# Graph attention on one core: the third group's widest tile gathers into the adjacency's buffers

## The edit

Tile 27 no longer takes slots of the ring. Its 18 slots lie in the buffers of the adjacency (integers, and part of the bf16 ones), which are free once the third group's lists are made; its fetches have a semaphore of their own and wait for the lists alone. They stand two in each step from step 17 to 24 and one in step 25, ahead of that step's other fetches. The tiles behind it (28 to 31) go on in the ring where tile 26 ended, and their fetches are listed as if tile 27 had none.

```diff
+    WIDE = FIRST[-1] + ORDER[-1].index(0)
     ring_at, ring_after, gathers, gather_step = [], [], [], []
+    end = 0
     for n in range(T):
-        at = ring_at[-1] + cap[n - 1] + 2 if n else 0
-        if at + cap[n] + 2 > RU:
-            at = 0
+        at = 0 if n == WIDE or end + cap[n] + 2 > RU else end
         ring_at.append(at)
-        held = [m for m in range(n) if ring_at[m] < at + cap[n] + 2 and at < ring_at[m] + cap[m] + 2]
-        ring_after.append(max(held, default=-1))
+        held = [m for m in range(n) if m != WIDE and ring_at[m] < at + cap[n] + 2 and at < ring_at[m] + cap[m] + 2]
+        ring_after.append(-1 if n == WIDE else max(held, default=-1))
...
+        if n != WIDE:
+            end = at + cap[n] + 2
...
-    for n in range(T):
+    for n in (n for n in range(T) if n != WIDE):
         for i in range(-1, cap[n]):
             last = max(last, n - 4, min(n - 2, ring_after[n] + 1), LISTED[group_of[n]])
             while 4 <= last < n - 2 and len(fetches.get(last, ())) >= (ODD_STEP if last % 2 else EVEN_STEP):
                 last += 1
             fetches.setdefault(last, []).append((n, i))
+
+    for i in range(-1, cap[WIDE]):
+        step = LISTED[-1] + (i + 1) // 2
+        at = sum(m == WIDE for m, _ in fetches.setdefault(step, []))
+        fetches[step].insert(at, (WIDE, i))
...
-        adj_i_sb = sb("adj_i_sb", [P, AB, HALF], i32)
-        adj_b_sb = sb("adj_b_sb", [P, BB, HALF], bf16)
+        adj_area = sb("adj_area", [P, AB * HALF + BB * HALF // 2])
+        adj_i_sb = adj_area[:, 0:AB * HALF].bitcast(i32).rearrange("p (b n) -> p b n", b=AB)
+        adj_b_sb = adj_area[:, AB * HALF:].bitcast(bf16).rearrange("p (b n) -> p b n", b=BB)
+        wide = adj_area[:, 0:(cap[WIDE] + 2) * 2 * D].rearrange("p (u n) -> p u n", n=2 * D)
...
+        def room(n):
+            return wide if n == WIDE else ring[:, ring_at[n]:ring_at[n] + cap[n] + 2, :]
+        def fetched(n):
+            return (wide_in, 16 * (cap[n] + 1)) if n == WIDE else (rows_in[n % GB], gathers[n])
...
                 if i < 0:
                     pool.wait_ge(rec_made, group_of[n] + 1)
-                    wait(pool, ctx_ready, max(ring_after[n], n - GB) + 1)
-                    wait(pool, x_kept, max(ring_after[n], n - GB) + 1)
+                    if n != WIDE:
+                        free = max(ring_after[n], n - GB)
+                        wait(pool, ctx_ready, free + 1)
+                        wait(pool, x_kept, free + 1)
```

More of the change, by code:

```diff
@@ L61, in graph_attention_kernel @@
     GB = 6
+    WIDE = FIRST[-1] + ORDER[-1].index(0)
     ring_at, ring_after, gathers, gather_step = [], [], [], []
+    end = 0
     for n in range(T):
-        at = ring_at[-1] + cap[n - 1] + 2 if n else 0
-        if at + cap[n] + 2 > RU:
-            at = 0
+        at = 0 if n == WIDE or end + cap[n] + 2 > RU else end
         ring_at.append(at)
-        held = [m for m in range(n) if ring_at[m] < at + cap[n] + 2 and at < ring_at[m] + cap[m] + 2]
-        ring_after.append(max(held, default=-1))
-        gathers.append((gathers[n - GB] if n >= GB else 0) + 16 * (cap[n] + 1))
+        held = [m for m in range(n) if m != WIDE and ring_at[m] < at + cap[n] + 2 and at < ring_at[m] + cap[m] + 2]
+        ring_after.append(-1 if n == WIDE else max(held, default=-1))
+        gathers.append((gathers[n - GB] if n >= GB and n - GB != WIDE else gathers[n - 2 * GB] if n >= 2 * GB else 0)
+                       + 16 * (cap[n] + 1))
+        if n != WIDE:
+            end = at + cap[n] + 2
         free = ring_after[n] + 1
@@ L282, in graph_attention_kernel @@
         rows_in = [sem(f"rows_in{b}") for b in range(GB)]
+        wide_in = sem("wide_in")
         x_kept = sem("x_kept")
@@ L534, in fetch @@
             def fetch(n, i):
-                s, u = sorted_at[n], ring_at[n]
+                s, to, signal = sorted_at[n], room(n), fetched(n)[0]
                 if i < 0:
                     pool.wait_ge(rec_made, group_of[n] + 1)
-                    wait(pool, ctx_ready, max(ring_after[n], n - GB) + 1)
-                    wait(pool, x_kept, max(ring_after[n], n - GB) + 1)
-                    pool.indirect_dma_start(ring[:, u:u + 2, :].rearrange("p u n -> p (u n)"), None, rec_dram,
+                    if n != WIDE:
+                        free = max(ring_after[n], n - GB)
+                        wait(pool, ctx_ready, free + 1)
+                        wait(pool, x_kept, free + 1)
+                    pool.indirect_dma_start(to[:, 0:2, :].rearrange("p u n -> p (u n)"), None, rec_dram,
                                             bass.IndirectOffsetOnAxis(rec[:, s, S:S + 1], 0),
-                                            bounds_check=N - 1, oob_is_err=False).then_inc(rows_in[n % GB], 16)
+                                            bounds_check=N - 1, oob_is_err=False).then_inc(signal, 16)
                 else:
-                    pool.indirect_dma_start(ring[:, u + 2 + i, :], None, kv_rows,
+                    pool.indirect_dma_start(to[:, 2 + i, :], None, kv_rows,
                                             bass.IndirectOffsetOnAxis(rec[:, s, i:i + 1], 0),
-                                            bounds_check=2 * N - 1, oob_is_err=False).then_inc(rows_in[n % GB], 16)
+                                            bounds_check=2 * N - 1, oob_is_err=False).then_inc(signal, 16)
             def inverse_root(w):
@@ L610, in keep_x @@
             def keep_x(n):
-                act.wait_ge(rows_in[n % GB], gathers[n])
+                act.wait_ge(*fetched(n))
                 wait(act, squared[0], n - 3)
-                nc.scalar.activation(x_res[:, n % 4, :], ring[:, ring_at[n], 0:D], ACT.Copy).then_inc(x_kept, 1)
+                nc.scalar.activation(x_res[:, n % 4, :], room(n)[:, 0, 0:D], ACT.Copy).then_inc(x_kept, 1)
             def weigh(n):
@@ L952, in score_rows @@
             def score_rows(n):
[L954 to L957, removed]
+                s, c = sorted_at[n], cap[n]
+                keys = room(n)[:, 1:c + 2, 0:D]
+                dve.wait_ge(*fetched(n))
+                link(nc.vector.tensor_tensor(keys, keys, room(n)[:, 0, D:2 * D].unsqueeze(1).to_broadcast([P, c + 1, D]), ALU.mult))
                 link(nc.vector.tensor_reduce(score[:, 0:c + 1, :], keys.rearrange("p c (h d) -> p c h d", h=H), AX.X, ALU.add))
@@ L968, in sum_values @@
             def sum_values(n):
-                u, c = ring_at[n], cap[n]
+                c = cap[n]
                 w = weight[n % 2][:, 0:c + 1, :]
-                values = ring[:, u + 1:u + c + 2, D:2 * D]
+                values = room(n)[:, 1:c + 2, D:2 * D]
                 by_head = values.rearrange("p c (h d) -> p c h d", h=H)
```

## The program it belongs to

```python
mask = adj.astype(jnp.float32) + jnp.eye(n, dtype=jnp.float32)
q = (h @ Wq.T + bq).reshape(n, N_HEADS, D_K)      # k and v alike
scores = jnp.einsum('nhd,mhd->hnm', q, k) / jnp.sqrt(jnp.float32(D_K))
scores = jnp.where(mask[None, :, :] == 0, jnp.float32(-1000000000.0), scores)
attn = jax.nn.softmax(scores, axis=-1)
ctx = jnp.einsum('hnm,mhd->nhd', attn, v).reshape(n, D_MODEL)
h1 = _layer_norm(h + ctx @ Wo.T + bo, ln1_g, ln1_b)
ff = jax.nn.relu(h1 @ W1.T + b1) @ W2.T + b2
return _layer_norm(h1 + ff, ln2_g, ln2_b)
```

## Baseline

| | |
|---|---|
| median of 3 runs | 668.24 us (666.99 to 669.42) |
| profiled execution | 669.35 us, span 667.6 us |
| TensorE busy | 513.3 us (77%) |
| VectorE busy | 480.8 us (72%) |
| ScalarE busy | 319.8 us (48%) |
| GpSimd busy | 362.8 us (54%) |
| 172 fetches of neighbours | 207.2 us on GpSimd, 1205 ns each |
| chain that ended last | DVE 46%, PE 23%, DMA 10%, issue 9%, POOL 7% |

### Profiler output for the unedited kernel

How to read it: one execution, slowest core, us unless ns; L and a number is a source line. 1 busy time by engine, 2 the same in 40 slices (tenths; PEclk the granted TensorE clock), 3 DMA queues, 4 the chain that set the end, 5 groups by cost and what they waited for, 6 DMA issues and landing times.

```text
span 667.6 us, 8453 instructions
## 1 busy us (share of the span) xinstructions
PE 513.3 (77%) x2354; PEld 390.6 (59%) x2354; DVE 480.8 (72%) x1150; ACT 319.8 (48%) x673; POOL 362.8 (54%) x389
## 2 busy tenths in 40 slices
PE   2899999806554379885969688999999776899990
PEld 1556655504332267663757567777787565787880
DVE  7565547639798978999849998999765979851112
ACT  1433443415664345764683431565655542646541
POOL 6412212157724558563774188788888888531123
PEclk9999999867856688897997888999999987999995
DMA  7999999999999656876882045445552354300001
GB/s 245 374 402 415 411 411 414 399 402 340 413 410 386 247 169 237 303 279 216 332 238 73 7 129 161 139 132 156 179 163 83 89 157 123 103 17 17 17 18 48
DMA packets 49136, 147.78 MB, mean 221 GB/s; under 512 B 13054, under 2 KB 24076, under 8 KB 40896
## 3 DMA queue, kind: packets, MB, share of 16 engines
q0 software_dynamic: 23792, 71.94, 32.1%
q1 hardware_dynamic: 25296, 75.26, 29.8%
HBM read 141.32 MB, written 20.97 MB: 243 GB/s over the span
## 4 chain that ended last, share of the span: by engine, by line
DVE 46%; PE 23%; DMA 10%; issue 9%; POOL 7%; ACT 3%; SPq 1%; POOLq 1%; DVEq 0%; ACTq 0%
DMA adj_i_sb<-in_adj 7%; DVE score L958 7%; DVE ring L957 7%; DVE ring L977 6%; PE bank L1258 5%; PE bank L1244 5%; DVE ring L981 4%; POOL ring L544 4%; PE bank L1135 3%; PE bank L1153 3%; PE bank L1183 2%; DVE words_left L802 2%; DMA ring<-rec_scratch,rec 1%; DVE words L806 1%; PE bank L1137 1%
## 5 line engine op out<-in xcount | busy, mean ns | idle before, releaser
L544 POOL DMA_INDIRECT ring<-rec_scratch,rec x172 | 207.2, 1205 | 52.2 <-issue 51.9
L604 ACT ACTIVATE adj_b_sb<-adj_i_sb 128x2048 bf16<-128x2048 int32 x64 | 121.9, 1906 | 94.2 <-DMA adj_i_sb<-in_adj 90.3
L1244 PE MATMUL bank<-h1T,w_sb 128*128 128x256 f32 x512 | 126.8, 401 | 13.8 <-ACT uT L678 13.8
L1258 PE MATMUL bank<-w_sb,uT 128*128 128x256 f32 x512 | 120.1, 389 | 3.5 <-ACT uT L678 3.4
L1244 PEld LDWEIGHTS bank<-h1T,w_sb 128*128 128x128 f32 x512 | 101.5, 203 | 32.0 <-issue 17.4
L1258 PEld LDWEIGHTS bank<-w_sb,uT 128*128 128x128 f32 x512 | 97.3, 195 | 18.8 <-ACT uT L678 6.1
L1153 PE MATMUL bank<-adj_b_sb,bit_diag 128*128 128x256 bf16 x512 | 78.7, 317 | 26.9 <-DVE adj_b_sb L793 21.6
L678 ACT ACTIVATE uT<-bank,cols 128x256 f32<-128x256 f32 x128 | 58.3, 474 | 73.4 <-PE bank L1244 73.3
L540 POOL DMA_INDIRECT ring<-rec_scratch,rec x32 | 50.2, 1568 | 66.3 <-issue 50.4
L1153 PEld LDWEIGHTS bank<-adj_b_sb,bit_diag 128*128 128x128 bf16 x512 | 56.9, 113 | 45.1 <-issue 23.9
L1135 PE MATMUL bank<-early,ring 128*128 128x512 f32 x128 | 63.8, 623 | 15.7 <-DMA early<-in_bv 11.7
(11 more groups left out here) (145 smaller groups left out, 706.6 us busy)
## 6 DMA issues: line engine op xcount, KB each, us to landing
adj_i_sb<-in_adj SPq DMA_DIRECT2D x64, 1024.0 KB, 9.4
rec_scratch<-y_sb POOLq DMA_DIRECT2D x12, 384.0 KB, 7.0
ring<-in_xT SPq DMA_DIRECT2D x32, 128.0 KB, 11.7
rec_scratch<-uT POOLq DMA_DIRECT2D x10, 384.0 KB, 8.1
rec_scratch<-ring POOLq DMA_DIRECT2D x10, 384.0 KB, 7.3
ring<-rec_scratch,rec POOLq DMA_INDIRECT x204, 5.0
rec_scratch<-in_x POOLq DMA_DIRECT2D x8, 384.0 KB, 9.3
w_sb<-in_w1T SPq DMA_DIRECT2D x1, 1024.0 KB, 12.1
```

What stands on the lines that cost most here:

```text
L544: pool.indirect_dma_start(ring[:, u + 2 + i, :], None, kv_rows, bass.IndirectOffsetOnAxis(rec[:, s, i:i + 1], 0), bounds_check=2 * N - 1, ...
L604: nc.scalar.activation(adj_b_sb[:, i % BB, :], adj_i_sb[:, i % AB, :], ACT.Square, accum_out=row_sum[:, t, half:half + 1]).then_inc(adj_ca ...
L1244: ins = nc.tensor.matmul(ff1_ps_at(u, f), w1_sb[:, k, f * P:(f + 1) * P], h1T[:, k, :], start=k == 0, stop=k == KD - 1)
L1258: nc.tensor.matmul(ff2_bank(u, i)[:, 0:D], uT[:, f, i * P:(i + 1) * P], w2_sb[:, f, :], start=f == 0, stop=False)
```

## A guess before measuring

GpSimd was taken to set the pace, with VectorE waiting for the rstd behind its fetch lists. 668.2 + 11.8 (nine more fetches) - 1.5 (step 30's wait given back) = 678.5 us, range 671 to 684 us.

## On the chip

New time over old: 1.017, so slower.

The kernel took 678.96 us, median of 4 runs (678.9 to 679.37), against 668.58 us before (4 runs, 666.99 to 669.42): ratio 1.017 with a 95% interval of 1.0149 to 1.0191 (the two medians alone give 1.016). So it is slower, by far more than the noise. The profiled execution's span is 677.6 us against 667.6.

What follows compares the result with a forecast made beforehand.

Steps and rivals of the forecast that it cites:

- the other room removes no wait: GpSimd's fetches between 400 and 574 us: gaps are about 0.3 us issue time, none waits for ring room.
- Nine fetches at 1.31 us, 11.8 us: GpSimd, steps 17 to 26: lists grow from 63 to 72 fetches, so VectorE's step 28 starts at about 552, not 539.9 us.
- the wait of 1.5 us on step 30 is given back: VectorE, step 30: its 1.52 us wait for the rstd absorbs delay, so it starts some 10.3 us later.
- TensorE has no room to catch up: TensorE, last four units from 580.89 us: works through them after VectorE's last wait without making up the delay.
- VectorE waits for the rstd on every even step: VectorE's even steps: each waits for GpSimd's rstd behind earlier fetch lists, 3.66 us on step 28, 1.52 us on step 30.
- 13 fetches fewer behind the wide tile's own steps: GpSimd behind the wide tile's steps: 13 fewer fetches' work would help the end come at about 664 us.
- The way to the other side: GpSimd's long fetches: if memory or full queue stalls them, two at a time spares it; about 664 us, faster chance 0.09.

## Looking back

### Why the prediction was right

The forecast was 678.5 us; 678.96 was measured. Its mechanism held in the runs. That the two agree to 0.5 us is in part luck: VectorE's delay was forecast 1.8 to 1.9 us too large, 1.6 us behind it were left out, and the two nearly cancelled.

**The cause.** The change put nine more fetches ahead of the rstd that VectorE needs at the head of step 28. GpSimd has no gap to put them in, and it computes the rstd only behind them. Steps 17 to 26 issue 72 fetches in place of 63, and the rstd of step 27 comes 135.49 us behind that of step 17 in place of 124.60. With the fetches left as they were made by the change, and the rstd alone computed ahead of the even steps' lists, the kernel took 672.5 us instead of 679.0. With the last four tiles' fetches put back into their late steps, so that 63 stand ahead again, it took 672.4 us. The first of these runs shows which result VectorE waits for; whether the same move would speed the kernel before as well wasn't tried. That it is the count of fetches that made this result late is shown by the second. The Trainium skill, "PSUM — Partial Sum Buffer", section "Engine vs sequencer instructions", calls GpSimd's queue strictly first in, first out; both runs agree.

**That the other room removes no wait** was right. With the wide tile in the adjacency's buffers and every fetch in its old step, the kernel took 668.1 us, 1.0016 times the kernel before (0.9993 to 1.004), with the same waits. All of the loss is in the order of the fetches.

**Nine fetches at 1.31 us, 11.8 us** was the right term, a little too large: the interval grew by 10.9 us. At 1.31 us a fetch, everything else on GpSimd between the two rstd took 42.1 us before (124.60 - 63 x 1.31) and 41.2 us after (135.49 - 72 x 1.31). What differs there is mostly how GpSimd's operations fall beside VectorE's long passes: the time by which its fetches and scatters lasted longer than 1.00 us adds up to 22.3 us before and 21.6 after. In addition the whole kernel ran 0.9 us earlier at step 17 (413.34 against 414.21). So step 28 began at 549.9 us and not at the forecast 552, 10.0 us later than before.

**That the wait of 1.5 us on step 30 is given back** was right in size: step 28 is 10.0 us late, step 30 8.4 us. But the way to the end doesn't lead over step 30's head any more. TensorE takes up step 29's context at 578.41 us in place of 568.44, 10.0 us later. Before the change it then waited 1.65 us for step 30's context; after it, it doesn't. That wait is what was given back on the path that decided.

**That TensorE has no room to catch up** was right, but the sum had nothing for what it lost besides. The stretch from step 30's head to TensorE's last matmul grew from 80.9 to 81.8 us. TensorE was busy for 78.3 us of it in place of 76.7, which filled the 1.65 us of the wait that was gone, and it waited 0.8 us more for ScalarE. Its granted clock was 1.00 in this stretch both times, so the clock isn't in this term. The stretch was 82.3 to 82.5 us in the three other runs that moved VectorE's steps, and 80.9 us where only the room was changed. From the last matmul to the end of the span another 0.7 us came on top (16.8 to 17.5 us). That doesn't go with the delay: it was 17.6 us with the rstd ahead of the lists, and 16.7 to 16.8 in the three other runs. Its cause stays open.

**Two readings in the forecast were wrong** and changed nothing. It said that VectorE waits for the rstd on every even step; before the change it did so on steps 22 to 30, and on steps 18 and 20 it didn't. And it counted 13 fetches fewer behind the wide tile's own steps; the lists from step 27 on have 6 in place of 15, nine fewer.

**The way to the other side**, as the forecast put it, was that the long fetches wait for memory or a full queue, so that two at a time would spare the stalls, and the lengthened early steps would be hidden. It fell. With the wide tile's fetches bunched six to a step instead, the kernel took 678.9 us, the same as with two a step: spreading them saves nothing. A fetch of 5.18 us stands in both traces, and both times it lies on VectorE's pass over the wide tile.

**How the loss divides.** Two things were folded into one in the forecast. The early delay (VectorE waits 10.2 us at step 24's head, 5.0 before the change) costs on its own: with 63 fetches ahead of step 27 but the wide tile still early, 4.7 us are lost (672.35 against 667.66). In that run and in the one with the rstd ahead, which lost 4.9 us, the chain passes to TensorE already at the wide tile's context (561.8 and 558.4 us), and TensorE's work sets the time from there. But it isn't added to the rest: with the lists up to step 22 as before, and with 72 fetches ahead of step 27, the loss was 11.3 us (678.91 against 667.66). VectorE takes the later of its own work and the gate, and the last gate that binds decides.

### What to carry to other kernels

Work that is spread "where it is cheap" on an engine without gaps delays all that stands behind it in that engine's order. Count what stands ahead of each result that another engine waits for, and take the count at the last such result that binds, not the total. Here two operations of the same engine had very different urgency: rows that are wanted steps later, and a 1 us rstd that is wanted at once. Putting the urgent one ahead of the list won back 6.4 us of the changed kernel with nothing else touched. Room that is freed is worth nothing where no fetch waited for room, and may do harm if a schedule takes it as leave to fetch earlier.

### What the runs showed of the hardware

A fetch on GpSimd takes 1.00 us alone. One that starts inside VectorE's multiplication of two SBUF tiles lasts, in nearly all cases of these traces, until about 0.9 us after that pass; on a reduction it takes nothing extra. In the kernel before (VectorE first, then GpSimd):

```profile
522.49 4.68 DVE L957 TENSOR_TENSOR ring<-ring 128x4352 f32<-128x4352 f32 x1
527.21 4.69 DVE L958 TENSOR_REDUCE score<-ring 128x136 f32<-128x4352 f32 x1
```

```profile
522.87 5.18 POOL L544 DMA_INDIRECT ring<-rec_scratch,rec  x1 [0.30 <-issue]
528.35 0.99 POOL L544 DMA_INDIRECT ring<-rec_scratch,rec  x1 [0.30 <-issue]
529.65 1.00 POOL L544 DMA_INDIRECT ring<-rec_scratch,rec  x1 [0.30 <-issue]
```

The first fetch starts 0.38 us into the multiplication and ends 0.88 us after it. The next two lie wholly in the reduction, of the same length, and take 1 us. After the change the same pair stands at 531.20 us (VectorE, 4.69 us) and 531.59 us (GpSimd, 5.18 us). A fetch that starts ahead of the pass isn't held: before the change one took 1.01 us at 546.28 us, 0.71 us ahead of a multiplication of 4.69 us. The Trainium skill, "SBUF — State Buffer", section "Who interferes with whom", says that a VectorE instruction with two SBUF inputs contends with a GpSimd instruction that reads SBUF, and that on trn2 a reduction never contends; these rows agree on both. The same section infers that a multiplication of this kind doesn't hold up the making of descriptors. For these indirect fetches, whose row numbers lie in SBUF, the rows show that the fetch is held; which part of it waits they don't show.

TensorE's granted clock fell after idle time and came back while the engine worked. After the change it waited 10.23 us for VectorE's context up to 566.98 us; its granted clock was 0.50 from 561 to 567 us (the level of 1.2 GHz), 0.69 from 567 to 572 us, and 1.00 from 572 to 578 us (the level of 2.4 GHz). Such a fall isn't the change's own: before it, after 8 us in which TensorE was busy for 1.6, the granted clock was 0.64 from 555 to 563 us. In the run with the last four tiles late, 16 matmuls of the feed-forward that start at 562.51 us, behind a wait of 6.50 us, take 5.71 us in the chain, with a granted clock of 0.61; 16 of the same line at 569.90 us take 3.47 us.
